# The router at steps 59 to 67, GpSimd's splits behind it, and the product for maxima ahead of the score product

### What is the reference?

```python
y = relu(patches @ W.T + b)                    # (16, 746, 128), patches of 5 frames
h = batchnorm(y) * gamma + beta
n = layernorm(h)
scores = einsum('bhqd,bhkd->bhqk', q(n), k(n)) / sqrt(16)
h = h + merge_heads(einsum('bhqk,bhkd->bhqd', softmax(scores), v(n))) @ Wo.T + bo
n = layernorm(h)
logits = n @ Wr + br
top, idx = top_k(logits, 1); gate = softmax(top, axis=1)
h = h + gate * (relu(n @ W1[idx] + b1[idx]) @ W2[idx] + b2[idx])
```

### Which lines change?

The router's nine operations on VectorE go from steps 65 to 71, 76 and 77 to steps 59 to 67, with g_diff in second place instead of seventh; the exponential on ScalarE that lies between them goes from step 74 to step 63. The ranks go from steps 78 to 82 and 87 to steps 82, 83, 86 to 88 and 90, and their product on TensorE from step 76 to step 80. GpSimd's splits wait for the router's last operation. In every step TensorE issues the product for the maxima ahead of the score product.

```diff
--- before.py
+++ after.py
@@ -77,7 +77,7 @@
     LN1_AT = (22, 23, 24, 26, 27, 28, 29, 31, 32)
     LN2_AT = (42, 43, 44, 46, 47, 48, 49, 51, 52)
     T_AT, INV_AT, MULT_AT, BACK_AT = (54, 57, 5, 8), (60, 11), (62, 13), (16, 19)
-    RANK_AT = (78, 79, 80, 81, 82, 87)
+    RANK_AT = (82, 83, 86, 87, 88, 90)
     SCATTER_AT = (0, 3, 6, 9, 12, 15)
     N_ST, N_MX, N_P = 3, 3, 3
     WIDE = 16
@@ -281,7 +281,7 @@
 
         FILLS = (("HTOK", 0, 1), ("HTOK", 1, 4), ("PROJ", 0, 30), ("PROJ", 1, 35), ("MAX1", 0, 42), ("XNT", 0, 47),
                  ("XNT", 1, 50), ("Q", 0, 54), ("Q", 1, 58), ("K", 0, 62), ("K", 1, 66), ("V", 0, 69), ("V", 1, 72),
-                 ("RANK", 0, 76), ("MAX0", 0, 88))
+                 ("RANK", 0, 80), ("MAX0", 0, 88))
         STAGE = {"V": 2, "MAX1": 0, "HTOK": 2, "XNT": 2, "PROJ": -1, "Q": 2, "MAX0": 1, "K": 2, "RANK": -1}
 
         def live(i, ahead):
@@ -619,6 +619,8 @@
                         norm_rows(nc.gpsimd, lambda t: rows[:, t, D:2 * D], lambda t: rows[:, t, 0:D],
                                   mv2, rstd2, s_ln2_p)
                 if live(i, 2) and not is_body(i, FIRST_BODY):
+                    if live(i, -1):
+                        pool.wait_ge(s_rt, (i - 1) * 10 + 9)
                     split(pool, nc.gpsimd, s_apart_p, i, "Q")
                     split(pool, nc.gpsimd, s_apart_p, i, "K")
                 if is_body(i, LAST_BODY):
@@ -745,8 +747,8 @@
                         max_out(i, i + 1, 0, "MAX0")
                     if s in (69, 72) and live(i, 2):
                         values_out(i, s // 72)
-                    if s == 74 and live(i, -1):
-                        act.wait_ge(s_rt, (i - 1) * 10 + 7)
+                    if s == 63 and live(i, -1):
+                        act.wait_ge(s_rt, (i - 1) * 10 + 2)
                         nc.scalar.activation(g_exp[:, :], g_diff[:, :], ACT.Exp).then_inc(s_gate, 1)
                     if s in (25, 27) and live(i, 3):
                         normed(i + 3, s // 27)
@@ -912,27 +914,27 @@
                     dve.wait_ge(s_ln2_p, r * 4 + 3)
                     nc.vector.reduce_max(top[:, :], logits[:, :, :], AX.X).then_inc(s_rt, 1)
                 elif k == 2:
+
                     dve.wait_ge(s_rt, r * 10 + 1)
+                    nc.vector.tensor_tensor(g_diff[:, :], top[:, :], top[:, :], ALU.subtract).then_inc(s_rt, 1)
+                elif k == 3:
                     nc.vector.tensor_tensor(scored[:, :, :], logits[:, :, :], per(top), ALU.is_equal)\
-                      .then_inc(s_rt, 1)
-                elif k == 3:
-                    dve.wait_ge(s_rt, r * 10 + 2)
-                    nc.vector.tensor_tensor(scored2[:, :, :], scored[:, :, :], rank_e[:, :, :], ALU.mult)\
                       .then_inc(s_rt, 1)
                 elif k == 4:
                     dve.wait_ge(s_rt, r * 10 + 3)
-                    nc.vector.reduce_max(best[:, :], scored2[:, :, :], AX.X).then_inc(s_rt, 1)
+                    nc.vector.tensor_tensor(scored2[:, :, :], scored[:, :, :], rank_e[:, :, :], ALU.mult)\
+                      .then_inc(s_rt, 1)
                 elif k == 5:
                     dve.wait_ge(s_rt, r * 10 + 4)
+                    nc.vector.reduce_max(best[:, :], scored2[:, :, :], AX.X).then_inc(s_rt, 1)
+                elif k == 6:
+                    dve.wait_ge(s_rt, r * 10 + 5)
                     nc.vector.tensor_tensor(picked[:, :, :], rank_e[:, :, :], per(best), ALU.is_equal)\
                       .then_inc(s_rt, 1)
-                elif k == 6:
-                    dve.wait_ge(s_rt, r * 10 + 5)
+                elif k == 7:
+                    dve.wait_ge(s_rt, r * 10 + 6)
                     nc.vector.tensor_tensor(onehot[:, 0:NT, :], picked[:, :, :], valid[:, :, :], ALU.mult)\
                       .then_inc(s_rt, 1)
-                elif k == 7:
-
-                    nc.vector.tensor_tensor(g_diff[:, :], top[:, :], top[:, :], ALU.subtract).then_inc(s_rt, 1)
                 elif k == 8:
                     dve.wait_ge(s_gate, r + 1)
                     nc.vector.reciprocal(g_inv[:, :], g_exp[:, :]).then_inc(s_rt, 1)
@@ -1012,10 +1014,10 @@
                     if s == 60 and is_body(i, FIRST_BODY):
                         split(dve, nc.vector, s_apart_v, i, "Q")
                         split(dve, nc.vector, s_apart_v, i, "K")
-                    if 65 <= s < 72 and live(i, -1):
-                        router(i, i - 1, s - 64)
-                    if s in (76, 77) and live(i, -1):
-                        router(i, i - 1, s - 68)
+                    if 59 <= s < 66 and live(i, -1):
+                        router(i, i - 1, s - 58)
+                    if s in (66, 67) and live(i, -1):
+                        router(i, i - 1, s - 58)
                     if s in RANK_AT and live(i, -1):
                         ranks(i, i - 1, RANK_AT.index(s))
 
@@ -1155,7 +1157,7 @@
                                     xn_t[:, part * HALF + first:part * HALF + first + n])
                 else:
 
-                    pe.wait_ge(s_rt, (i - 1) * 10 + 6)
+                    pe.wait_ge(s_rt, (i - 1) * 10 + 7)
                     quad(to[:, 0:(NT + 1) * E], before[:, :], onehot[:, :, :].rearrange("p t e -> p (t e)"), stop=False)
                     for t in range(NT):
                         quad(to[:, E * (t + 1):(NT + 1) * E].rearrange("p (t e) -> p t e", e=E), ones_b[:, :],
@@ -1202,23 +1204,22 @@
                     pe.wait_ge(s_exp, B * STEPS)
                     pe.wait_ge(s_red, B * STEPS)
                 for s in range(STEPS):
+                    b, m = maximum_of(i, s)
+                    if 0 <= b < B:
+
+                        h, t, half = m // 12, m % 12 // 2, m % 2
+                        if m % 48 == 0:
+                            pe.wait_ge(s_ld[m // 48], b * 192 + 192)
+                        wait(pe, s_red, b * STEPS + (m + 1 - N_MX))
+                        quad(mx_bank[m % N_MX][:, 0:HALF], q_rows[b % 2][0:KR, h, D * t:D * (t + 1)],
+                             k_rows[b % 2][0:KR, h, half * HALF:(half + 1) * HALF]).then_inc(s_mx, 1)
                     if live(i, 0):
-
                         g, qh, kt, h, j = step_of(s)
                         if s % 48 == 0:
                             pe.wait_ge(s_mrow, i * 64 + 32 * (g + 1))
                         wait(pe, s_exp, scores(i, s) - N_ST)
                         quad(st_bank[s % N_ST][0:kn(kt), 0:HALF], k_rows[par][0:KM, h, D * kt:D * kt + kn(kt)],
                              q_rows[par][0:KM, h, qh * HALF:(qh + 1) * HALF]).then_inc(s_st, 1)
-                    b, m = maximum_of(i, s)
-                    if 0 <= b < B:
-
-                        h, t, half = m // 12, m % 12 // 2, m % 2
-                        if m % 48 == 0:
-                            pe.wait_ge(s_ld[m // 48], b * 192 + 192)
-                        wait(pe, s_red, b * STEPS + (m + 1 - N_MX))
-                        quad(mx_bank[m % N_MX][:, 0:HALF], q_rows[b % 2][0:KR, h, D * t:D * (t + 1)],
-                             k_rows[b % 2][0:KR, h, half * HALF:(half + 1) * HALF]).then_inc(s_mx, 1)
                     for n, after in enumerate(WEIGH_AT):
 
                         p = (s - after) // PASS
```

More of the change, by code:

```diff
@@ L1204, in body @@
                 for s in range(STEPS):
[L1205 to L1212, removed]
                     b, m = maximum_of(i, s)
@@ L1221, in body @@
                              k_rows[b % 2][0:KR, h, half * HALF:(half + 1) * HALF]).then_inc(s_mx, 1)
+                    if live(i, 0):
+                        g, qh, kt, h, j = step_of(s)
+                        if s % 48 == 0:
+                            pe.wait_ge(s_mrow, i * 64 + 32 * (g + 1))
+                        wait(pe, s_exp, scores(i, s) - N_ST)
+                        quad(st_bank[s % N_ST][0:kn(kt), 0:HALF], k_rows[par][0:KM, h, D * kt:D * kt + kn(kt)],
+                             q_rows[par][0:KM, h, qh * HALF:(qh + 1) * HALF]).then_inc(s_st, 1)
                     for n, after in enumerate(WEIGH_AT):
```

### Where does the old version spend its time?

The page is one execution under the profiler, slowest core; times in us unless marked ns, Lnnn a source line. Parts: engine busy times, 40 slices in busy tenths (PEclk is TensorE's granted clock), DMA queues, the critical chain, the costliest instruction groups (busy, mean ns, idle before and its releaser), DMA issues.

```text
span 1306.8 us, 53959 instructions
## 1 busy us (share of the span) xinstructions
PE 1190.1 (91%) x21394; PEld 733.7 (56%) x21394; DVE 1128.1 (86%) x3027; ACT 952.7 (73%) x2482; POOL 609.3 (47%) x592
## 2 busy tenths in 40 slices
PE   6479999999999999999999999999999964999996
PEld 3334645555464645454555555464644424999996
DVE  8488899999999999999999999999999734777774
ACT  5326878888787878787878888787877752777774
POOL 2151426455463727364545455463722322665664
PEclk9677999999999999999999999999999986999998
DMA  7234141332415050405141423415050243333331
GB/s 185 58 62 97 37 75 53 83 81 61 106 36 113 22 121 15 121 15 121 42 93 58 79 78 63 107 34 120 16 120 8 69 124 98 101 105 105 101 104 47
DMA packets 79582, 102.42 MB, mean 78 GB/s; under 512 B 15964, under 2 KB 73171, under 8 KB 78910
## 3 DMA queue, kind: packets, MB, share of 16 engines
q1 hardware_dynamic: 70192, 78.62, 25.7%
q0 software_dynamic: 8416, 20.22, 5.8%
q10 hardware_dynamic: 762, 0.55, 0.1%
HBM read 60.90 MB, written 39.00 MB: 76 GB/s over the span
## 4 chain that ended last, share of the span: by engine, by line
PE 46%; DVE 40%; DMA 4%; issue 2%; ACT 2%; SPq 1%; POOL 1%; POOLq 0%; DVEq 0%; ACTq 0%
DVE half_max L979 27%; PE psum L1114 20%; PE psum L1179 8%; PE psum L1251 7%; PE psum L1261 7%; DMA arena<-max_rows 3%; PE psum L1119 2%; DVE stats L828 1%; DVE by_tok L861 1%; DVE onehot L931 1%; DVE merged_t L882 1%; DVE g_diff L935 1%; DVE rows L901 1%; ACT max_rows L676 1%; DVE rows L941 1%
## 5 line engine op out<-in xcount | busy, mean ns | idle before, releaser
L979 DVE TENSOR_REDUCE half_max<-psum 128x1 f32<-128x373 f32 x1536 | 765.3, 532 | 46.8 <-PE psum L1114 39.7
L719 ACT ACTIVATE arena<-psum 128x373 f32<-128x373 f32 (+1 forms) x1536 | 646.6, 490 | 160.8 <-PE psum L1114 154.6
L1114 PE MATMUL psum<-k_rows,arena 96*32 96x373 bf16 x6144 | 525.9, 331 | 42.4 <-DVE half_max L979 30.9
L1114 PE MATMUL psum<-arena,k_rows 98*32 98x373 bf16 x6144 | 517.1, 327 | 7.9 <-ACT arena L719 3.8
L1114 PEld LDWEIGHTS psum<-k_rows,arena 96*32 96x32 bf16 x6144 | 181.5, 96 | 262.4 <-DVE half_max L979 176.5
L1179 PE MATMUL psum<-arena,values 128*32 128x373 f32 (+1 forms) x3072 | 316.1, 480 | 0.3 <-ACT arena L719 0.2
L1114 PEld LDWEIGHTS psum<-arena,k_rows 98*32 98x32 bf16 x6144 | 177.3, 96 | 152.7 <-ACT arena L719 65.8
L580 POOL DMA_INDIRECT routed_rows_dram<-rows,pos_i x96 | 95.8, 997 | 228.0 <-DVE tok_id L970 112.2
L631 POOL DMA_INDIRECT out_dram<-arena,slot_id x102 | 120.6, 1182 | 87.0 <-DVE arena L1079 69.3
L592 POOL TENSOR_TENSOR rstd<-var_eps,minus_half 128x6 f32<-128x6 f32 x16 | 21.7, 1353 | 196.8 <-DVE var_eps L836 196.8
L1179 PEld LDWEIGHTS psum<-arena,values 128*32 128x32 f32 (+1 forms) x3072 | 101.1, 111 | 20.8 <-issue 1.3
(11 more groups left out here) (176 smaller groups left out, 1421.5 us busy)
## 6 DMA issues: line engine op xcount, KB each, us to landing
arena<-q_parts_dram SPq DMA_DIRECT2D x192, 93.2 KB, 4.4
k_rows<-k_parts_dram SPq DMA_DIRECT2D x192, 93.2 KB, 4.4
arena<-routed_rows_dram SPq DMA_DIRECT2D x102, 130.0 KB
q_parts_dram<-q_part SPq DMA_DIRECT2D x48, 186.5 KB
k_parts_dram<-k_part SPq DMA_DIRECT2D x48, 186.5 KB, 1.9
arena<-in_x_t_dram SPq DMA_DIRECT2D x3, 703.1 KB, 16.2
seq<-in_w_dram SPq DMA_DIRECT2D x1, 2048.0 KB, 8.6
seq<-in_w_dram SPq DMA_DIRECT2D x8, 256.0 KB, 7.9
```

The costliest lines, as they stand in the source:

```text
L719: nc.scalar.activation(probs[0:kn(kt), G % N_P, j, :], st_bank[s % N_ST][0:kn(kt), 0:HALF], ACT.Exp).then_inc(s_exp, 1)
L979: nc.vector.tensor_reduce(half_max[:, m:m + 1], mx_bank[m % N_MX][:, 0:HALF], AX.X, ALU.max)\
L1114: last = nc.tensor.matmul(dst[n:n + m], weights[:, n:n + m], moving, start=start, stop=stop)
```

### How long did it take before?

| | |
|---|---|
| median of 3 runs | 1305.49 us (1303.03 to 1305.82) |
| profiled execution, its own time | 1308.59 us |
| span of its profile | 1306.8 us |
| granted TensorE clock, mean | 0.961 |
| PE busy | 1190.1 us (91%) |
| DVE busy | 1128.1 us (86%) |
| ACT busy | 952.7 us (73%) |
| POOL busy | 609.3 us (47%) |
| chain that ended last, by engine | PE 46%, DVE 40%, DMA 4%, issue 2%, ACT 2% |
| chain, largest lines | DVE half_max L979 27%, PE psum L1114 20%, PE psum L1179 8% |

### Faster or slower?

New time over old: 0.9898, so faster.

The changed kernel took 1291.28 us, the median of nine runs (1288.85 to 1295.10), against 1304.61 us for the kernel before, measured beside it. The ratio is 0.9898, 95% interval 0.9883 to 0.9914: faster by 1.0%, about 13.3 us. The forecast was 24 us less, 1281 us, with a range of 1264 to 1296.

A forecast was written before the change was run, and what follows sets the result against it. VectorE was taken to set the pace at steps 65 to 78 of 13 bodies, with TensorE nearly level once the holding is gone. 1305.5 - 30 + 9 - 3 = 1281 us, range 1264 to 1296.

The forecast's parts named there:

- 3.2 us a body, of which 2.3 come back: Router operations on VectorE, held by GpSimd's tensor_tensor: 3.2 us excess per body, 2.3 us of it regained, 30 us over 13 bodies.
- The forecast's 30 us: Gain from the router no longer being held by GpSimd's splits: 2.3 us per body over 13 bodies.
- The splits will hold the maxima's residue or the place product once, 9 us: Later splits, ending near steps 84 to 88, may hold one of these VectorE operations: 0.7 us per body, 9 us lost.
- The forecast's rule of two SBUF inputs: VectorE's two-input SBUF operations wait for GpSimd's tensor_tensor; 3.2 us excess per body.
- The swapped products bring 3 us: One maximum fed before each of TensorE's two waits for the rows of maxima: 0.2 us per body, 3 us gained.
- the first term: Router beside GpSimd's norm, no longer held by its splits: 30 us gained.
- the third: Swapped products on TensorE, feeding one maximum before each wait for the rows of maxima: 3 us gained.
- the second: Later splits holding the maxima's residue or the place product once: 9 us lost.
- The way to the other side: GpSimd's tensor_scalar holds VectorE just as well, and the row of maxima comes late: 1312 us; slower given 0.05.
- Its hint: The rank product's 0.62 us on VectorE, as a possible sign that GpSimd's tensor_scalar holds VectorE too.

### Why was the prediction right in direction and too large?

**The mechanism: right, and it is the main cause of the measured outcome.** The forecast read three router operations of 1.0 to 1.2 us as held by GpSimd's tensor_tensor. With these subtractions replaced by one-input operations, and nothing moved, the kernel fell from 1303.7 to 1276.6 us and onehot from 1.07 to 0.20 us. In the changed kernel the router's five slow operations average 0.12 to 0.21 us; with the router's move and the wait alone, without the new order of products, it took 1291.2 us, the same as with it. Without GpSimd's wait ahead of its splits two of them were held again, the rank product and the gate product, and the kernel took 1297.7 us. The forecast left out a fourth operation held in this way: the router's first comparison took 0.34 us and ended at 694.45, the subtraction before it at 694.39. The Trainium skill, page "SBUF — State Buffer", section "Who interferes with whom", calls the port pair that VectorE and GpSimd share an exclusive lock and names a tensor_tensor with both inputs in SBUF among what waits for it. By that rule the two should end together, and the traces agree: 698.35 and 698.28 us, 703.75 and 703.72, 690.14 and 690.08.

**"3.2 us a body, of which 2.3 come back": right for the holding, too much for this change.** Without subtractions on GpSimd and with the router in its old places, 27 us came back of 39 us less of VectorE's busy time: 2.1 us of 3.0 in each of 13 bodies, as the chain is then mostly TensorE's. Both sizes are close to the forecast's. The forecast's 30 us was 3 us too high for that. In the new places, again without subtractions on GpSimd, only 23 us came (ratio 0.9824), so the term was 7 us too large: 3 us of it the estimate, 4 us what the new places or the new order cost, for which the forecast had no term. VectorE was busy as long in both, so these 4 us are not more work of VectorE. Whether they come from the router's place, the ranks' or the products' order wasn't separated, and the cause stays open.

**"The splits will hold the maxima's residue or the place product once, 9 us": right in size, wrong in the operation.** It was the conversion of tok_id, a one-input operation of six elements a partition, which went from 0.157 to 0.917 us on average. The changed kernel had ratio 0.9898, and 0.9824 once GpSimd's subtractions were gone: 9.7 us, with VectorE 9.3 us less busy. Moving the conversion by three steps gave 5.9 us of it and left the maxima's conversion to be held instead. The forecast's rule of two SBUF inputs was too narrow. The same section of the Trainium skill lists cast and copy among what can take the shared pair. The trace agrees for the cast: it ended at 699.38 us, the subtraction beside it at 699.34.

**"The swapped products bring 3 us": right by itself, nothing here.** Alone in the kernel before, the exchange brought 3.5 us (ratio 0.9973). On top of the router's move it brought nothing: 0.9894 without it, 0.9898 with it, intervals overlapping. TensorE's waits for the rows of maxima fell from 21 to about 10 us in both kernels that have it, and time moved by far less.

**The sum.** Forecast: 30 - 9 + 3 = 24 us. Measured: 23 for the router's release in its new places (the order included), less 10 for the new holding, 13 us. Seven of the eleven missing microseconds lie in the first term, three in the third, one in the second. The split between the first and the third takes the order to be worth nothing in the new places, as it was with the subtractions there; without them it wasn't run alone. Each of these differences of two ratios is uncertain by about 3 us.

**The way to the other side** (GpSimd's one-input operations hold VectorE as well, 1312 us) did not come. The whole router lies beside its norm or just after it, at 0.2 us each. Its hint was real all the same. The rank product's 0.62 us, from 694.84 to 695.46 us, lay beside this operation of GpSimd, and not beside a subtraction:

```profile
694.59 2.10 POOL L380 TENSOR_SCALAR q_part<-q_rest 128x746 bf16<-128x746 f32 x1 [0.20 <-POOL q_rest L378]
```

In all 13 bodies it ended 0.87 us after the start of this tensor_scalar, and not at its end: a hold too, but a shorter one. Beside the norm, the product that normalises the heads takes 0.70 us against 0.55 elsewhere, 2.2 us in all.

### What carries over to other kernels?

When a tiny operation takes a microsecond, lay its end beside the ends of the other engine's operations: if they agree to some hundredths, it is held, and what counts is the kind and the time of the other's work, not its own size. Moving the holder can move the hold to another victim. List every operation that will lie under it in the new place, conversions too, and put there only work that was seen to pass. And take what an engine's saved time is worth from how near the next engine is: here 39 us less on VectorE were worth 27, since TensorE was close behind.

### What did the runs show of the hardware?

- A conversion from SBUF to SBUF of six elements a partition is held behind GpSimd's tensor_tensor as long as a two-input operation is: 1.09 us against 0.16. Not held in the same 1.5 us: reductions, from PSUM (0.54 us) and from SBUF (the maxima's, 0.20), and an addition with one input in PSUM (0.15).
- GpSimd's tensor_scalar of 2.1 us held VectorE for a part of its time only. Two-input operations that began 0.24 to 0.63 us after its start all ended 0.82 to 0.90 us after it: the rank product in the kernel before (0.62 us), and with only such operations in the splits g_diff (0.39 to 0.44, in the old places) and the place product (0.35, in the new ones). Those that began 0.80 us after its start or later took no longer than unheld: picked at 0.80 us and onehot at 1.38, both 0.19 us, in the changed kernel without GpSimd's wait. So part of onehot's 0.20 us is where it happened to lie. A conversion was held at the other end: in the changed kernel with only such operations in the splits, that of the maxima began 1.61 us after the start, took 0.51 us and ended 0.03 us after the tensor_scalar, while that of tok_id, begun at 1.08 us, took 0.16. The page of the Trainium skill named above has the later one wait for the whole instruction; for this kind these measurements differ, and they decide.
- GpSimd's one-input operation on 746 elements took 2.10 us, its two-input one 1.50 to 1.61 us, and still the kernel with the longer ones was 2% faster.
